# Context read as two halves of 77 rows, its 128-row layout loaded later, first expert loads two groups later, last squares in another order

## The chip, the core and the metric

The kernel runs on one core of a Trainium2 chip. The core has five engines that run on their own: TensorE (PE in the profile; its weight loads are PEld), VectorE (DVE), ScalarE (ACT), GpSimd (POOL) and SyncE (SP), and 16 DMA engines that all of their transfers share. The metric is device time in microseconds (us), from start to end of one execution; the median of several executions is compared.

## The reference, cut to what matters

`x` is 2 × 2048 tokens of 512 numbers, `ctx` is 2 × 154 context rows of 512 numbers. First every context row is aligned to the tokens by dynamic time warping, then a mixture of eight experts (two for each token) is added.

```
D = sqrt(max(|ctx_i|^2 + |xn_j|^2 - 2 ctx_i . xn_j, 0))      # 154 x 2048 for each batch, xn = layernorm(x)
R[i, j] = D[i, j] + min(R[i-1, j], R[i, j-1], R[i-1, j-1])
path = backtrack(R)                                          # from the last cell to the first
x = x + tanh(g_xattn) * sum of the ctx rows that the path puts on token j
logits = layernorm(x) @ gate_w.T;  two best experts of 8, softmax over the two
x = x + tanh(g_ffn) * sum_e w_e * (layernorm(x) @ expert_w[e].T)
```

## The kernel before

The work has stages that follow one another on the clock.

**Distances (to 80 us).** The 4096 tokens are eight groups of 512 (`NG`, in the order `ORDER`), each a load of 1 MB. PE runs, group by group: the transposes of a group's tokens (`transposes(i)`, line 1459, 16 of them), the products of tokens and context (`products(i)`, line 1472, 16), and the turning back of the squared distances of the group before (`turned_back(i)`, line 1482, 8). ACT copies the transposes out (line 1219), takes the roots of the variances (`roots`, lines 1182 and 1185), and for each of 16 units (`distances(u)`: a group and one of two halves of 77 context rows) a clipping pass (line 1229) and a square root (line 1238). DVE takes the statistics of each group (`stats(i)`, lines 733 and 736) and scales the products into squared distances (`squares_by_token`, line 754). SP's queue issues the loads and writes each unit's rows to DRAM (line 447), from where a skewed read (`chunk`, line 457) brings them back, eight steps of the recurrence at a time.

**What starts it.** The products need the context centred and transposed (`aT`, 154 columns and 8 of the gate). In the kernel before the context comes in as `am`, its rows 0 to 127, and `ar`, rows 128 to 153 (three copies, 96 partitions, because a later stage wants them so; POOL first zeroes these). DVE centres each part (`ctx_centred(r)`, lines 714, 717 and 720), PE transposes it (`context(n)`, line 1433), ACT writes it scaled by -2 into `aT` (lines 1194 and 1195). PE's own order is: ten warming products, the gate's transposes, `context` of `am`, `transposes(0)`, `context` of `ar`, `transposes(1)`, `products(0)`, `context_norms` (lines 1441 and 1442).

```
for n in range(B): context(n)
transposes(0)
for n in range(B, 2 * B): context(n)
transposes(1)
```

SP's queue holds `am`, the first token group, the three `ar`, then the other seven groups, then five writes of padding. Two loads of one number each, copied to 128 partitions (`gates`, lines 1176 and 1177), stand on ACT's queue.

**Recurrence (68 to 155 us).** DVE runs 108 steps (`step(s)`, lines 826, 827, 830, 836 and 839), one wave of all 128 lanes each. Step 8 is the first that needs `chunk(1)`, and with it the last units' distances. Between steps 0 to 4 DVE does the squares of the last group, then the clipping of the last two units (`last_squares_by_row`, line 770), which ACT takes the root of. Beside the steps PE adds up the tables of moves and transposes the experts' weights, the first two of which ACT's queue loads at group 2 (line 1261).

**Then**: the way back through the tables (DVE, to 235 us), the alignment and gating, and 78 tiles of expert products on PE (to the end).

## Time and profile before

| | us |
|---|---|
| median of 3 runs | 624.5 (623.51 to 625.67) |
| the profiled execution | 623.45 |
| its span, first to last instruction | 621.6 |
| PE busy in the span | 468.9 (75%) |
| DVE busy | 286.5 (46%) |
| ACT busy | 241.4 (39%) |
| POOL busy | 237.3 (38%) |
| mean granted TensorE clock | 0.870 of 2.4 GHz |

The profiled execution is 1.85 us longer than its span (start and end lie around it), and 1.05 us under the median. The busy shares are means over stages with different limits: what matters for an edit is which wait ends last in its stage.

### The profile page before, as it was taken

The numbers are of one execution on the slowest core, as the hardware profiler recorded it, in microseconds if no ns is written. First come the engines' busy times: TensorE is split into PE (matmuls) and PEld (weight loads), VectorE is DVE, ScalarE is ACT, GpSimd is POOL, SyncE is SP. The second block draws the span as 40 slices with busy tenths as digits, with TensorE's granted clock in tenths as the row PEclk, the third lists the DMA queues.
The fourth block names the chain that finished last, engine by engine and source line by source line (L and its number), as shares of the span: only waits on it lengthen the run. The fifth ranks groups of instructions, "written<-read, shape, count | busy, mean of one in ns | idle before, by whom it ended". The sixth has DMA issues, their size and how long they took to land.

```text
span 621.6 us, 7820 instructions
## 1 busy us (share of the span) xinstructions
PE 468.9 (75%) x2118; PEld 276.3 (44%) x2118; DVE 286.5 (46%) x1522; ACT 241.4 (39%) x449; POOL 237.3 (38%) x228
## 2 busy tenths in 40 slices
PE   5999667567100001828999999999999999999994
PEld 5999644344100001315445544444444444444441
DVE  4878989999988885999861400000000000000000
ACT  4477685444400000484779322222222333333331
POOL 5900230000000000004432456676567667666853
PEclk9899877977555555776999999999999999999998
DMA  8962269710051004376878957787787778678875
GB/s 253 391 221 74 70 153 251 188 27 1 0 202 69 1 1 141 124 283 214 272 191 245 283 98 134 136 160 135 120 162 133 134 141 153 113 140 153 147 125 67
DMA packets 56108, 91.78 MB, mean 148 GB/s; under 512 B 19263, under 2 KB 19263, under 8 KB 55907
## 3 DMA queue, kind: packets, MB, share of 16 engines
q0 software_dynamic: 18016, 43.00, 37.5%
q1 hardware_dynamic: 33523, 39.88, 19.5%
q10 hardware_dynamic: 4528, 8.41, 4.2%
q8 instruction: 19, 0.31, 0.2%
q14 instruction: 22, 0.18, 0.1%
HBM read 50.05 MB, written 41.21 MB: 147 GB/s over the span
## 4 chain that ended last, share of the span: by engine, by line
PE 59%; DVE 31%; DMA 4%; issue 4%; ACT 1%; POOL 0%; SPq 0%; POOLq 0%; ACTq 0%; DVEq 0%
PE psum L1694 40%; DVE met L923 5%; PE psum L1679 5%; PE psum L1472 5%; DVE waves L836 5%; DVE tokens L926 3%; DVE tokens L861 3%; DVE shf L827 2%; PE psum L1459 2%; DVE tokens L839 2%; DVE tokens L985 2%; PE psum L1621 2%; DVE tokens L830 2%; DMA ar<-in_ctx_dram 1%; DVE waves L826 1%
## 5 line engine op out<-in xcount | busy, mean ns | idle before, releaser
L1694 PE MATMUL psum<-big,tokens 128*128 x624 | 280.6, 593 | 0.3 <-ACT tokens L1393 0.3
L1694 PEld LDWEIGHTS psum<-big,tokens 128*128 128x128 f32 x624 | 112.5, 190 | 112.9 <-issue 112.9
L637 POOL DMA_INDIRECT tokens<-x_rows,gather_ids x78 | 79.1, 1014 | 45.7 <-issue 21.3
L650 POOL DMA_INDIRECT out_dram<-work,add_ids x40 | 63.2, 1580 | 53.6 <-DMA out_dram<-work,add_ids 26.3
L650 POOL DMA_INDIRECT out_dram<-prow,add_ids x38 | 59.9, 1577 | 45.9 <-DMA out_dram<-prow,add_ids 11.9
L657 POOL DMA_DIRECT2D out_dram<-tokens x2 | 1.8, 912 | 172.3 <-DVE tokens L985 172.3
L1403 ACT ACTIVATE work<-psum,tile_shares 128x512 f32<-128x512 f32 x40 | 27.5, 686 | 99.4 <-PE psum L1694 93.5
L1403 ACT ACTIVATE prow<-psum,tile_shares 128x512 f32<-128x512 f32 x38 | 26.1, 686 | 92.1 <-PE psum L1694 92.1
L1364 ACT ACTIVATE stage<-tokens,nm 128x512 f32<-128x512 f32 x32 | 21.7, 713 | 96.8 <-DVE tokens L985 96.7
L1679 PEld LDWEIGHTS psum<-ident,tokens 128*128 128x128 f32 x312 | 39.0, 143 | 39.0 <-issue 33.7
L1590 PE MATMUL psum<-side,work 128*128 128x2 f32 x8 | 1.9, 356 | 70.9 <-DVE work L944 70.9
L1393 ACT COPY tokens<-psum 128x512 f32<-128x512 f32 x78 | 45.0, 579 | 12.2 <-PE psum L1679 12.2
L1679 PE MATMUL psum<-ident,tokens 128*128 128x128 f32 x312 | 47.3, 275 | 1.3 <-DMA tokens<-x_rows,gather_ids 1.3
L836 DVE TENSOR_TENSOR_SCAN waves<-waves,shf,tokens 128x65 f32<-128x65 f32 x108 | 37.9, 351 | 2.4 <-DMA tokens<-dist_rows 2.4
L1472 PE MATMUL psum<-aT,big 128*128 128x162 f32 x256 | 37.7, 305 | 0.0
L1472 PEld LDWEIGHTS psum<-aT,big 128*128 128x128 f32 x256 | 36.6, 194 | 0.0
L1590 PEld LDWEIGHTS psum<-side,work 128*128 128x128 f32 x8 | 1.8, 327 | 71.0 <-DVE work L944 71.0
L923 DVE SCALAR_TENSOR_TENSOR met<-tokens 128x70 bf16<-128x70 bf16 x108 | 31.5, 292 | 3.8
L1621 PE MATMUL psum<-sm,prow 128*128 128x512 bf16 x96 | 29.1, 415 | 1.4 <-DVE tokens L985 1.4
L826 DVE TENSOR_TENSOR waves<-waves 128x64 f32<-128x64 f32 x108 | 24.3, 225 | 0.1
L985 DVE SCALAR_TENSOR_TENSOR tokens<-psum,tgates,tokens 128x512 f32<-128x512 f32 x32 | 22.3, 743 | 2.5 <-PE psum L1623 2.1
L1350 ACT ACTIVATE aT<-tokens,nm 128x512 f32<-128x512 f32 x32 | 23.0, 719 | 1.1
(320 smaller groups left out, 614.2 us busy)
## 6 DMA issues: line engine op xcount, KB each, us to landing
tokens<-in_x_dram SPq DMA_DIRECT2D x16, 1024.0 KB, 11.1
stage<-in_L_ffn_expert_w_dram ACTq DMA_DIRECT2D x8, 1024.0 KB, 6.2
x_rows<-stage SPq DMA_DIRECT2D x32, 256.0 KB, 2.5
out_dram<-tokens SPq DMA_DIRECT2D x6, 1024.0 KB, 8.1
tokens<-dist_rows SPq DMA_DIRECT2D x52, 64.0 KB, 2.2
dist_rows<-work SPq DMA_DIRECT2D x16, 160.0 KB, 2.0
out_dram<-tokens POOLq DMA_DIRECT2D x2, 1024.0 KB, 5.1
dist_rows<-prow SPq DMA_DIRECT2D x5, 256.0 KB, 10.4
```

What stands on the lines that cost most here:

```text
L637: pool.indirect_dma_start(out=xin[:, n % UX, :], out_offset=None, in_=x2_d[b][:, :], in_offset=bass.IndirectOffsetOnAxis(ap=gids[:, b, j:j ...
L650: pool.indirect_dma_start(out=out_d.rearrange("b t c -> (b t) c"), in_=yout(n), in_offset=None, out_offset=bass.IndirectOffsetOnAxis(ap=ai ...
L826: v.tensor_tensor(mring[:, s % 3, 1:W1], up[:, 0:W], up[:, 1:W1], ALU.min).then_inc(s_min, 1)
L836: v.tensor_tensor_scan(own, mring[:, s % 3, :], dring[:, s // CS % DR, s % CS, :], shf[:, s % 2, 0:1], ALU.min, ALU.add).then_inc(s_row, 1)
L923: v.scalar_tensor_tensor(met[:, :], words[:, s + 1, :], words[:, s + 1, TW - 1:TW], itab[:, s, :], ALU.is_equal, ALU.mult, accum_out=words ...
L985: v.scalar_tensor_tensor(x[:, t, :], psum[:, bank(t), :], tgates[:, 0:1], x[:, t, :], ALU.mult, ALU.add).then_inc(s_x1, 1)
L1393: nc.scalar.copy(xinT[:, n % UX, :, :].rearrange("p c n -> p (c n)"), psum[:, n % UP, :]).then_inc(s_yc, 1)
L1403: nc.scalar.mul(yout(n), psum[:, UP + n % UP, :], scale[:, b, j:j + 1]).then_inc(s_ye, 1)
L1472: ins = nc.tensor.matmul(to, xT[:, c, at + k * P:at + (k + 1) * P], aT[:, b, c, :], start=(c == 0), stop=(c == CH - 1))
L1621: nc.tensor.matmul(psum[:, bank(t), :], pmain[:, b, cols], sm[:, b, j, 0:C], start=(j == 0), stop=False)
L1679: ins = nc.tensor.transpose(psum[:, n % UP, c * P:(c + 1) * P], xin[:, n % UX, c * P:(c + 1) * P], ident[:, :])
L1694: ins = nc.tensor.matmul(psum[:, UP + n % UP, :], xinT[:, n % UX, c, :], expT[:, bass.ds(own, 1), c, :].rearrange("p o d -> p (o d)"), sta ...
```

## The change

The context comes in a second time, and first: two loads of 77 rows of both batches into `ctxh` (part of the buffer that the experts' weights use later). `ctx_centred(h)` and `context(n)` work on these halves, so that both transposed parts have 77 columns, and ACT copies each with one instruction. `am` and `ar`, which later stages still use, are loaded behind the first four token groups; POOL, which splits them into bf16 parts, waits for the loads and no longer for DVE. The matrix that turned the norms of the rest rows is gone, with one of the two products of `context_norms`. The context rows' means, which ACT scaled from `cmv` into the gate's ninth column, now come from four small products in `ctx_gate` with `cmean`, which one more DVE instruction fills. The experts' first loads, and behind them the two gate loads, are issued at group 4 instead of group 2 and the start. The roots of group 7 are taken ahead of the distances of group 5. Of the last two units, ACT clips the first and DVE the second; the last group's squares come after steps 0 and 1 and after step 2, in place of after steps 2 and 4.

```diff
--- before.py
+++ after.py
...
 
         stagef = sb("stage", [P, 2 * GT * C])
         stage = stagef[:, :].rearrange("p (h k c) -> p h k c", h=2, k=GT)
-        ctxc = stage[:, 0, :, :]
+        ctxc = stage[0:H, 0, :, :]
+        ctxh = stage[0:H, 1, :, :]
+        aam = aa[:, 0, :]
+        spare = prow[:, B * T:2 * B * T].bitcast(F32)[:, 2 * GT * SG:]
+        cmean = spare[:, 0:2 * B * G].rearrange("p (h b e) -> p h b e", h=2, b=B)
...
+            for h in range(2):
+                sp.dma_start(ctxh[:, 2 * h:2 * h + 2, :], ctx_d[:, h * H:(h + 1) * H, :].rearrange("b p c -> p b c")).then_inc(
+                    s_ch, 16)
+            for g in ORDER[:4]:
+                sp.dma_start(x[:, GT * g:GT * g + GT, :], x_v[g]).then_inc(s_x[g], 16)
             sp.dma_start(am[:, :, :], ctx_d[:, 0:SM, :].rearrange("b p c -> p b c")).then_inc(s_ctx, 16)
-            for g in ORDER[:1]:
-                sp.dma_start(x[:, GT * g:GT * g + GT, :], x_v[g]).then_inc(s_x[g], 16)
             sp.wait_ge(s_zero, 1)
             for k in range(3):
                 sp.dma_start(ar[32 * k:32 * k + SR, :, :],
                              ctx_d[:, SM:S, :].rearrange("b p c -> p b c")).then_inc(s_ctr, 16)
-            for g in ORDER[1:]:
+            for g in ORDER[4:]:
                 sp.dma_start(x[:, GT * g:GT * g + GT, :], x_v[g]).then_inc(s_x[g], 16)
...
-            def ctx_centred(r):
-                a = am if r == 0 else ar[0:SR3, :, :]
-                n = P if r == 0 else SR3
-                if r == 0:
-                    v.wait_ge(s_ctx, 16)
-                else:
-                    v.wait_ge(s_ctr, 48)
+            def ctx_centred(h):
+                v.wait_ge(s_ch, 32)
                 for b in range(B):
-                    ins = v.bn_stats(cst[0:n, r, b, :], a[:, b, :])
+                    ins = v.bn_stats(cst[0:H, h, b, :], ctxh[:, 2 * h + b, :])
                 link(ins)
                 for b in range(B):
-                    ins = v.bn_aggr(cmv[0:n, r, b, :], cst[0:n, r, b, :])
+                    ins = v.bn_aggr(cmv[0:H, h, b, :], cst[0:H, h, b, :])
                 link(ins)
                 for b in range(B):
-                    ins = v.tensor_scalar(ctxc[0:n, 2 * r + b, :], a[:, b, :], cmv[0:n, r, b, 0:1], None, ALU.subtract)
+                    ins = v.tensor_scalar(ctxc[:, 2 * h + b, :], ctxh[:, 2 * h + b, :], cmv[0:H, h, b, 0:1], None,
+                                          ALU.subtract)
                 ins.then_inc(s_cc, 1)
...
+                v.tensor_scalar(cmean[:, :, :, E], cmv[:, :, :, 0], -2.0, None, ALU.mult).then_inc(s_aam, 1)
...
             def last_squares_by_row():
-                for u in (NU - 2, NU - 1):
-                    b, h, g = UNITS[u]
-                    v.wait_ge(s_d2, u + 1)
-                    v.wait_ge(s_dd, u - 1)
-                    if h:
-                        v.wait_ge(s_aab, 2)
-                    v.tensor_scalar(dsq[0:HP, u % 2, :], psum[0:HP, u % 2, :], (aab if h else aam)[0:HP, b:b + 1], 0.0,
-                                    ALU.add, ALU.max).then_inc(s_dv, 1)
-
+                u = NU - 1
+                b = UNITS[u][0]
+                v.wait_ge(s_d2, u + 1)
+                v.wait_ge(s_dd, u - 1)
+                v.wait_ge(s_aab, 2)
+                v.tensor_scalar(dsq[0:HP, u % 2, :], psum[0:HP, u % 2, :], aab[0:HP, b:b + 1], 0.0,
+                                ALU.add, ALU.max).then_inc(s_dv, 1)
+
+            v.memset(cmean[:, :, :, :], 0.0)
...
-            for s in range(0, 3):
+            for s in range(0, 2):
                 step(s)
             squares_by_token(NG - 1, (0, 1))
-            for s in range(3, 5):
-                step(s)
+            step(2)
             squares_by_token(NG - 1, (2, 3))
             last_squares_by_row()
-            for s in range(5, NS):
+            for s in range(3, NS):
                 step(s)
...
         @block.scalar
         def _(act):
             act.dma_start(gw[:, :], gate_d).then_inc(s_gin, 16)
-            act.dma_start(gates[:, 0:1], bass.AP(gx_d.tensor, gx_d.offset, [[0, P], [1, 1]])).then_inc(s_gates, 16)
-            act.dma_start(gates[:, 1:2], bass.AP(gf_d.tensor, gf_d.offset, [[0, P], [1, 1]])).then_inc(s_gates, 16)
 
...
-                b, r = n % B, n // B
+                b, h = n % B, n // B
                 act.wait_ge(s_aTp, n + 1)
-                lo, cnt = (0, SM) if r == 0 else (SM, SR)
-                got = psum[:, AT[n], 0:CH * cnt].rearrange("p (c i) -> p c i", c=CH)
-                if r == 0:
-                    nc.scalar.mul(aT[:, b, :, 0:H], got[:, :, 0:H], -2.0)
-                nc.scalar.mul(aT[:, b, :, S + H - lo - cnt:S + H - max(lo, H)][:, :, ::-1],
-                              got[:, :, max(lo, H) - lo:cnt], -2.0).then_inc(s_aT, 1)
+                got = psum[:, AT[n], 0:CH * H].rearrange("p (c i) -> p c i", c=CH)
+                rows = aT[:, b, :, h * H:(h + 1) * H]
+                nc.scalar.mul(rows[:, :, ::-1] if h else rows, got, -2.0).then_inc(s_aT, 1)
...
                 b, h, g = UNITS[u]
-                if u < NU - 2:
+                if u < NU - 1:
                     act.wait_ge(s_d2, u + 1)
                     if h:
                         act.wait_ge(s_aab, 2)
                     if u >= 2:
                         act.wait_ge(s_dd, u - 1)
-                    nc.scalar.activation(dsq[0:HP, u % 2, :], psum[0:HP, 6 + u % 2, :], ACT.Relu,
+                    nc.scalar.activation(dsq[0:HP, u % 2, :], psum[0:HP, u % 2 if u == NU - 2 else 6 + u % 2, :], ACT.Relu,
                                          bias=(aab if h else aam)[0:HP, b:b + 1]).then_inc(s_dq, 1)
                     act.wait_ge(s_dq, u + 1)
                 else:
-                    act.wait_ge(s_dv, u + 3 - NU)
+                    act.wait_ge(s_dv, 1)
                 if u >= 2:
...
                     copy(i, c)
                 roots(i - 1)
-                if i == 2:
+                if i == NG - 1:
+                    roots(i)
+                if i == 4:
                     act.wait_ge(s_aTp, 2 * B)
                     for e in range(2):
                         act.dma_start(stage[:, e, :, :], exp_v[e]).then_inc(s_w[e], 16)
+                    for k, gate_value in enumerate((gx_d, gf_d)):
+                        act.dma_start(gates[:, k:k + 1], bass.AP(gate_value.tensor, gate_value.offset,
+                                                                 [[0, P], [1, 1]])).then_inc(s_gates, 16)
                 for h in range(2):
                     distances(2 * (i - 2) + h)
-            roots(NG - 1)
...
                 for to, n, at in ((cgx, P, 320), (cgr, SR3, 352)):
-                    nc.scalar.mul(to[:, :, 0:E], psum[0:n, 3, at:at + B * G].rearrange("p (b e) -> p b e", e=G)[:, :, 0:E],
+                    nc.scalar.mul(to[:, :, :].rearrange("p b e -> p (b e)"), psum[0:n, 3, at:at + B * G],
                                   -0.5).then_inc(s_cgc, 1)
-                for r, (to, n) in enumerate(((cgx, P), (cgr, SR3))):
-                    nc.scalar.mul(to[:, :, E], cmv[0:n, r, :, 0], tgates[0:n, 0:1]).then_inc(s_cgc, 1)
 
...
             def context(n):
-                b, r = n % B, n // B
-                pe.wait_ge(s_cc, r + 1)
+                pe.wait_ge(s_cc, n // B + 1)
                 if n == B:
                     pe.wait_ge(s_gwc, B + 1)
-                cnt = SM if r == 0 else SR
                 for c in range(CH):
-                    ins = nc.tensor.transpose(psum[:, AT[n], c * cnt:(c + 1) * cnt], ctxc[0:cnt, n, c * P:(c + 1) * P],
-                                              ident[0:cnt, 0:cnt])
+                    ins = nc.tensor.transpose(psum[:, AT[n], c * H:(c + 1) * H], ctxc[:, n, c * P:(c + 1) * P],
+                                              ident[0:H, 0:H])
                 ins.then_inc(s_aTp, 1)
...
-                nc.tensor.matmul(psum[0:HP, 7, P:P + B], turnm[:, :], aam, start=True, stop=False)
-                nc.tensor.matmul(psum[0:HP, 7, P:P + B], turnr[0:SR, :], aar, start=False, stop=True).then_inc(s_aab, 1)
+                nc.tensor.matmul(psum[0:HP, 7, P:P + B], turn_h[0:H, :], aa[0:H, 1, :], start=True, stop=True).then_inc(s_aab, 1)
...
                     for h in range(2):
                         for c in range(CH):
                             rows = aT[:, b, c, 0:H] if h == 0 else aT[:, b, c, H:S][:, ::-1]
-                            ins = nc.tensor.matmul(psum[0:G, 3, b * S + h * H:b * S + (h + 1) * H], gwT[:, c, :], rows,
-                                                   start=(c == 0), stop=(c == CH - 1))
+                            nc.tensor.matmul(psum[0:G, 3, b * S + h * H:b * S + (h + 1) * H], gwT[:, c, :], rows,
+                                             start=(c == 0), stop=False)
+                        ins = nc.tensor.matmul(psum[0:G, 3, b * S + h * H:b * S + (h + 1) * H], cmean[0:H, h, b, :],
+                                               ident[0:H, 0:H], start=False, stop=True)
                 ins.then_inc(s_cg, 1)
...
-            pe.wait_ge(s_dq, NU - 2)
-            pe.wait_ge(s_dv, 2)
+            pe.wait_ge(s_dq, NU - 1)
+            pe.wait_ge(s_dv, 1)
+            pe.wait_ge(s_aam, 2)
...
```

PE's first instructions. `stage` is the buffer of centred context rows, `tokens` the token groups, `aT,big` the products. Before:

```order
L1433 MATMUL psum<-ident,stage 128x128 x8
L1459 MATMUL psum<-ident,tokens 128x128 x16
L1433 MATMUL psum<-ident,stage 128x26 x8
L1459 MATMUL psum<-ident,tokens 128x128 x16
L1472 MATMUL psum<-aT,big 128x162 x16
L1441 MATMUL psum<-ctx_norms,waves 80x2
L1442 MATMUL psum<-ctx_norms,waves 80x2
```

After:

```order
L1430 MATMUL psum<-ident,stage 128x77 x8
L1455 MATMUL psum<-ident,tokens 128x128 x16
L1430 MATMUL psum<-ident,stage 128x77 x8
L1455 MATMUL psum<-ident,tokens 128x128 x16
L1468 MATMUL psum<-aT,big 128x162 x16
L1438 MATMUL psum<-ctx_norms,waves 80x2
```

The order is the same; the two context pieces are 77 columns wide each, and one product of the norms is gone.

SP's queue at the start, as a difference:

```order
-L429 DMA am<-in_ctx_dram 128x2x512
-L431 DMA tokens<-in_x_dram 128x4x512
-L434 DMA ar<-in_ctx_dram 26x2x512 x3
-L437 DMA tokens<-in_x_dram 128x4x512 x7
+L434 DMA stage<-in_ctx_dram 77x2x512 x2
+L437 DMA tokens<-in_x_dram 128x4x512 x4
+L438 DMA am<-in_ctx_dram 128x2x512
+L441 DMA ar<-in_ctx_dram 26x2x512 x3
+L444 DMA tokens<-in_x_dram 128x4x512 x4
```

The two halves lead, and `am` and `ar` moved behind the fourth group.

DVE at the end of the distances, after the change (`prow` are squares by token, `work` the clipped unit, `waves` and `shf` the steps):

```order
L842 TENSOR_TENSOR tokens<-waves 128x64
L757 TENSOR_SCALAR prow<-psum,inverse_roots 128x162
L764 COPY x_gate<-psum 128x8
L757 TENSOR_SCALAR prow<-psum,inverse_roots 128x162
L764 COPY x_gate<-psum 128x8
L772 TENSOR_SCALAR work<-psum,aab 80x512
L829 TENSOR_TENSOR waves<-waves 128x64
```

Three steps stand ahead of these squares in place of five, and one clipping behind them in place of two.

## Rows read from the trace of the kernel before

**Rows 1.** Chain of waits in order of time: start us, us, what; to the recurrence

```profile
2.73 9.10 DMA ar<-in_ctx_dram
...
15.05 2.67 PE psum L1459 x16
17.72 5.30 PE psum L1472 x32
23.33 1.90 PE psum L1459 x16
25.23 4.42 PE psum L1472 x32
...
73.13 0.65 PE psum L1482 x4
...
75.24 0.64 ACT work L1238
75.89 2.22 DMA dist_rows<-work
78.14 1.96 DMA tokens<-dist_rows
80.12 0.35 DVE waves L836
```

**Rows 2.** Windows of 2 us: PE, PEld, DVE, ACT, POOL busy, PE clock, DMA share, GB/s

```profile
4.00:6.00 2.00, 2.00 (x12) 2.00 (x12) 1.71 (x5) 1.30 (x3) 0.00 (x0) 1.00 0.69 199
6.00:8.00 2.00, 1.89 (x17) 1.51 (x15) 0.70 (x2) 0.88 (x5) 1.23 (x1) 1.00 0.74 203
...
16.00:18.00 2.00, 2.00 (x11) 2.00 (x10) 2.00 (x4) 1.57 (x4) 1.92 (x2) 0.50 1.05 387
```

**Rows 3.** SP's loads of token group 0 (L431) and of the next group (L437)

```profile
L431 SPq DMA_DIRECT2D tokens<-in_x_dram x1: 456/456/456, 1.3 to 1.3; - x1
DMA to landing us min/median/max: 9.1/9.1/9.1
...
L437 SPq DMA_DIRECT2D tokens<-in_x_dram x1: 601/601/601, 3.2 to 3.2; - x1
DMA to landing us min/median/max: 11.1/11.1/11.1
```

**Rows 4.** DMA packets between 5 and 7 us

```profile
DMA packets 279, 0.33 MB, mean 164 GB/s; under 512 B 119, under 2 KB 119, under 8 KB 279
```

**Rows 5.** Timeline of the start: start us, us, engine, line, operation

```profile
4.22 1.28 DVE L714 BATCH_NORM_STATS2 ctx_stats<-am 128x6 f32<-128x512 f32 x2 [0.80 <-DMA am<-in_ctx_dram]
...
5.82 0.88 DVE L720 TENSOR_SCALAR stage<-am,ctx_moments 128x512 f32<-128x512 f32 x2
...
6.79 1.09 PE L1433 MATMUL psum<-ident,stage 128*128 128x128 f32 x8
...
14.38 0.67 PE L1433 MATMUL psum<-ident,stage 26*128 26x26 f32 x8 [1.94 <-DVE stage L720]
...
21.12 0.17 DVE L744 RECIPROCAL inverse_roots<-roots 128x8 f32<-128x8 f32 x1
```

**Rows 6.** Timeline at the moved expert loads and at group 4's distances

```profile
26.24 1.07 ACTq L1261 DMA_DIRECT2D stage<-in_L_ffn_expert_w_dram  x2
...
44.19 0.68 ACT L1229 ACTIVATE work<-psum,ctx_norms 80x512 f32<-80x512 f32 x1 [1.77 <-PE psum L1482]
```

**Rows 7.** Timeline of the last squares

```profile
68.62 2.37 PE L1472 MATMUL psum<-aT,big 128*128 128x162 f32 x16
...
73.13 1.12 PE L1482 MATMUL psum<-ident,prow 128*80 128x128 f32 x8 [2.13 <-DVE prow L754]
73.80 0.75 DVE L770 TENSOR_SCALAR work<-psum,ctx_norms 80x512 f32<-80x512 f32 x1 [0.66 <-PE psum L1482]
```

**Rows 8.** Waits up to 130 us: engine, line, waited for: us in total, times, longest

```profile
POOL tokens L585 <- DVE mv L736: 32.7, 1, 32.7
...
DVE waves L836 <- DMA tokens<-dist_rows: 2.4, 1, 2.4
```

More of the change, by code:

```diff
@@ L276, in flamingo_block @@
         s_x = [sem(f"x_in{g}") for g in range(NG)]
+        s_ch = sem("ctx_halves_in")
         s_ctx = sem("ctx_in")
@@ L408, in flamingo_block @@
         right = [max(q - 1, 0) for q in range(NB)]
-        CONSTS = 15
+        CONSTS = 14
         AHEADS = 5
@@ L515, in _ @@
             pool.wait_ge(s_big, 1)
-            for a in (turnm, turnr, flips, last):
+            for a in (turn_h, flips, last):
                 nc.gpsimd.memset(a[:, :], 0.0).then_inc(s_pc, 1)
@@ L533, in _ @@
                            allow_small_or_imprecise_dtypes=True).then_inc(s_const, 1)
-            pool.wait_ge(s_pc, 6)
-            nc.gpsimd.affine_select(out=turnm[:, :], in_=turnm[:, :], compare_op=ALU.not_equal, fill=1.0,
-                                    base=1 - S, pattern=[[1, HP]], channel_multiplier=1).then_inc(s_const, 1)
-            nc.gpsimd.affine_select(out=turnr[:, :], in_=turnr[:, :], compare_op=ALU.not_equal, fill=1.0,
-                                    base=1 - SR, pattern=[[1, HP]], channel_multiplier=1).then_inc(s_const, 1)
+            pool.wait_ge(s_pc, 5)
+            nc.gpsimd.affine_select(out=turn_h[:, :], in_=turn_h[:, :], compare_op=ALU.not_equal, fill=1.0,
+                                    base=1 - H, pattern=[[1, HP]], channel_multiplier=1).then_inc(s_const, 1)
             for b in range(B):
@@ L557, in _ @@
                            allow_small_or_imprecise_dtypes=True).then_inc(s_late, 1)
-            nc.gpsimd.memset(gwT[:, :, E], 1.0 / C).then_inc(s_late, 1)
-            pool.wait_ge(s_cc, 2)
+            nc.gpsimd.memset(gwT[:, :, E], 0.0).then_inc(s_late, 1)
+            pool.wait_ge(s_ctx, 16)
+            pool.wait_ge(s_ctr, 48)
             n = 0
```

7 lines of the change are left out of this document (3 added, 4 removed).

## The prediction

> **What bounds the kernel now.** I read the chain of waits in order of time first. Up to 80 us it has three pieces. It begins with the loads of the context's rest rows `ar`: 9.10 us, until 11.85 [rows 1]; only then can DVE centre them. From 14.38, when PE gets the centred rows [rows 5], the chain stays on PE: the second group's transposes at 15.05, the first products at 17.72, and then a round for each group of transposes (1.90 us), products (4.42 us) and a turning back. The third piece begins when PE turns the last squares back at 73.13; it goes through ACT's root at 75.24, a write of 2.22 us and a read of 1.96 us to step 8 of the recurrence at 80.12, for which DVE has waited 2.4 us [rows 1, 8]. From there to the end the change alters nothing that lies on the chain. So it can save what it takes off the start of PE's run, and what it takes off the piece from 73.13 to 80.12.
>
> The windows show two more things. DMA moves only 199 and 203 GB/s between 4 and 8 us, where 387 is reached at 16 us; and TensorE's clock is at 0.50 (1.2 GHz) from 16 us on, after PE had stood idle for parts of 8 to 14 us [rows 2]. The products that ran then took 5.30 us, the next ones 4.42 [rows 1].
>
> All sums are made against the profiled execution, 623.45 us; the median of the runs shown is 1.05 us above it, and the forecast is put against that median.
>
> **Part 1, the context as halves.** The first context load lands when DVE stops waiting, at 4.22 [rows 5], with 512 KB. The halves are 616 KB. The 104 KB more are 0.3 us at 387 GB/s and 0.5 us at 200; that gives 4.5 us at best. No row has a load of 77 rows, so that it may be spread worse than 128 rows: for the other end I add the whole 1.35 us that 512 KB need at 387 GB/s, which is 6.0. I take 5.0, near the better end, since the load of 128 rows is the nearest row. DVE needs 2.48 us for a part (4.22 to 5.82 plus 0.88) [rows 5], which I keep for 77 partitions, as each lane works on the same 512 columns. Both halves are centred at 5.0 + 4.96 = 10.0. PE's eight transposes took 0.67 us at 26 columns and 1.09 at 128 [rows 5]; at 77 they take 0.88.
>
> The Trainium skill (DMA: Bandwidth & Descriptors, "Why a DMA increments its semaphore by 16 and not by 1") states that a load is split over the largest number of engines up to 16 that divides its slowest dimension, which is 11 for 77, and thus speaks against halves of 77. By it each of 11 engines would bring 28 rows, an estimate of 5.2 us for the landing in place of 5.0, and the sum would be the same, as the next paragraph leaves 0.2 us of room. No row before shows it.
>
> **Part 2, the token groups.** Group 0 landed at 1.3 + 9.1 = 10.4 and the next one at 3.2 + 11.1 = 14.3 [rows 3]. Two things change ahead of them. `ar`, 312 KB, goes behind, and the halves are 104 KB more than `am`: 208 KB less ahead of the second group, 0.54 us at 387 GB/s, and 104 KB more ahead of group 0, 0.27 us. And the two gate loads go: of 279 packets between 5 and 7 us, 119 were under 512 bytes [rows 4], and those are theirs. What the rate lacked of 387 between 4 and 8 us is 2 × (1 − 199/387) + 2 × (1 − 203/387) = 1.9 us. Between nothing and this lies what their going returns (a slow start of the DMA engines would stay); more is possible too, since the rate was also low until 10 us. I take 1.9, because the packets stand just in that stretch. So group 0 lands at 8.8 and the second at 11.9, between 11.9 and 13.8.
>
> PE then: transposes of group 0 from 8.8 to 10.8; second context half to 11.7 (centred at 10.0, so it doesn't wait); transposes of the second group from 11.9 to 13.8. They ended at 17.72 before: **3.9 us**. DVE can follow: it began the first squares at 21.12 [rows 5], 6.7 us behind the centred rest rows, which is now 16.7, ahead of the first products' end at 18.2.
>
> **Part 3, the clock.** With PE idle for 1 us near 7.5 and hardly after that, I expect 2.4 GHz through the first products: 4.42 in place of 5.30, **0.9 us**. If the clock falls all the same, this term is 0, and the transposes, counted at 1.90 in part 2, may take their old 2.67 [rows 1], which makes it −0.8. One norm product less: between the products' end, 23.02, and 23.33 lie two of them, so **0.1 us**.
>
> **Part 4, last squares.** The last products end at 68.62 + 2.37 = 70.99, and PE then waits 2.13 us for DVE's squares [rows 7], which stood behind two more steps. With those steps moved behind, the squares of the last quarter follow the products at once: 0.3 us of latency and 0.44 us for one, so PE turns back at 71.75, 1.4 us sooner. Then DVE clipped one unit after the other, 0.75 us each [rows 7], and the second root began at 75.24 [rows 1]. Now ACT clips the first unit in 0.68 [rows 6] from 72.4 and takes its root in 0.64 to 73.7, while DVE clips the second from 72.9 to 73.65. The second root begins at 73.75: **1.5 us** sooner in all, and write, read and step 8 follow. The two steps moved behind are covered: from the last clip to step 8 lie 4.9 us, of which three steps and the start of a fourth filled 2.5 and the wait 2.4 [rows 1, 8]; five steps fill 4.2 at most. If the cover were gone, each step would cost 0.8.
>
> **What costs nothing, and why.** The expert and gate loads at group 4 take ACT's queue 1.07 us [rows 6] and about as much again; ACT stands idle for 1.77 us there [rows 6], and PE wants its next result, the copies, a round later. Where the cover is too short the excess delays that group's distances only. `am` and `ar` land some 4 us later, and POOL's splitting with them; behind it POOL waited 32.7 us [rows 8]. Groups 4 to 7 stand behind 824 KB more in SP's queue, 2.1 us, but PE uses a group in over 6.3 us and DMA brings it in 2.7. The four products with `cmean` and the two ACT instructions less lie beside the recurrence, where DVE sets the pace. The roots of group 7 ahead of group 5's distances take 0.5 us of ACT and come sooner than needed.
>
> **Sum.** 3.9 + 0.9 + 0.1 + 1.5 = 6.4 us. 623.45 − 6.4 = 617.05 for an execution like the profiled one, and 624.5 − 6.4 = **618.1** against the median.
>
> **Rivals.**
> - *The tokens stay late* (0.14): the low rate was the engines' start and not the gate loads, the second group lands at 13.8, its transposes end at 15.7. Then part 2 is worth 2.0 and the time is 620.0. For it: a slow rise of the engines would look the same. Against: the small packets stand in that stretch.
> - *The clock falls all the same* (0.10): 0.9 to 1.7 us are lost, 619.0 to 619.8.
> - *The last part gives nothing* (0.06): the last unit waits for an earlier write or for ACT, 619.6.
> - *All three together* (0.06): only 2.0 + 0.1 are left, 622.4, about the bound of no change.
> - *Slower* (0.04): the 77 rows aren't spread, and one engine reads all 308 rows of 2 KB. At a sixteenth of 387 GB/s a row takes 0.085 us, so they land at 2.85 (4.2 less 1.35) + 26.1 = 28.9; with DVE's 4.96, 0.88 and 1.9, the second transposes end at 36.6 in place of 17.72. 18.9 less 2.5 from the other terms is 16.4 us more, 640.9. It decides when the halves land after 12.6 us, that is with one or two engines. Against it: 26 rows were loaded without any such delay in sight (`ar` landed 1.5 us behind group 0).
>
> **Numbers.** The forecast has 0.60. A measurement of this kernel can tell about 0.3%, 1.9 us, from no change. Forecast and the first three rivals are faster than that: 0.90; the fourth is within it: 0.06; the last is slower: 0.04. The range takes in the first three rivals and, at its lower end, 1.5 us for the spread of runs and a start that gets more back: 616.6 to 621.0.
>
> **What would show it.** Right: DVE starts on the halves near 5 us, the second group's transposes end near 13.8, PE's clock shows 1.00 in the windows from 8 to 22, the first products take near 4.4 us, the third group's transposes start near 18.4 in place of 23.33; PE waits 0.8 us in place of 2.13 for the last squares; step 8's scan comes 6.4 us sooner, near 73.7, still behind a wait of about 1 us for DMA. Wrong: a landing of the halves behind 6 us, PE idle before the second group's transposes, a clock at 0.5 there, or a distance between step 8 and the end that has changed by over 1 us.

## The result and the profile after

The changed kernel takes 620.54 us (median of 10 runs, 619.68 to 622.94), the kernel before 624.01 (10 runs, 621.35 to 625.67). The ratio is 0.996, 95% interval 0.9941 to 0.9978: faster by 1.4 to 3.7 us (the two medians alone lie 3.5 apart), where 6.4 were forecast. The profiled execution takes 620.15, its span is 618.3 against 621.6.

The chain of waits after (start us, us, what), the rows that answer to [rows 1]:

```profile
1.65 8.58 DMA tokens<-in_x_dram
10.27 3.53 PE psum L1455 x16
13.79 0.64 PE psum L1430 x8
14.44 1.75 PE psum L1455 x16
16.18 4.42 PE psum L1468 x32
20.68 1.81 PE psum L1455 x16
...
29.99 7.75 DMA dist_rows<-work
...
41.81 0.52 ACTq L1260
42.35 0.53 ACTq L1262
42.91 0.62 ACTq L1262
...
73.07 2.11 DMA dist_rows<-work
75.20 2.00 DMA tokens<-dist_rows
77.22 0.35 DVE waves L839
```

Read three marks in it. The third group's transposes start at 20.68, 2.65 us sooner than before. Step 8's scan starts at 77.22, 2.90 sooner than 80.12. So the start brought 2.65 and all the rest only 0.25, although the last part brought its 1.5: something between 20 and 64 us took 1.2 back. From step 8 to the end of the span it is 541.1 us against 541.5 before, no change. Two kinds of row are new on the chain: a write of 7.75 us and three issues on ACT's queue. Before, the chain stayed on PE in that stretch.

The windows of the start (columns as in [rows 2]):

```profile
2.00:4.00 2.00, 1.53 (x7) 1.53 (x8) 0.80 (x19) 1.28 (x3) 0.29 (x1) 1.00 0.59 202
4.00:6.00 2.00, 2.00 (x11) 2.00 (x11) 0.00 (x0) 1.08 (x3) 0.00 (x0) 1.00 0.83 222
6.00:8.00 2.00, 1.44 (x10) 1.12 (x8) 1.83 (x5) 0.36 (x3) 0.00 (x0) 1.00 1.02 353
8.00:10.00 2.00, 0.75 (x8) 0.60 (x8) 1.97 (x6) 0.75 (x2) 1.36 (x1) 1.00 1.05 409
10.00:12.00 2.00, 1.73 (x9) 1.73 (x10) 1.90 (x8) 0.59 (x1) 1.94 (x12) 0.62 1.05 390
12.00:14.00 2.00, 2.00 (x13) 2.00 (x12) 2.00 (x4) 1.34 (x3) 1.57 (x11) 0.53 1.06 389
```

DMA moves 353 GB/s from 6 us on and 409 from 8, where in the kernel before it was still at 294 from 10 to 12 us:

```profile
10.00:12.00 2.00, 1.53 (x14) 1.53 (x15) 0.15 (x1) 0.84 (x2) 1.57 (x10) 1.00 1.03 294
```

But from 2 to 6 us it moves only 202 and 222 GB/s now. PE is busy for 0.75 us of the two from 8 to 10, and then its clock is down at 0.5 (1.2 GHz) for most of 10 to 14 us: the clock fell earlier than before (the 0.50 of [rows 2] stood at 16 to 18), now on the transposes of group 0, which take 3.53 us.

The timeline, from the start to the last squares:

```profile
6.10 1.28 DVE L715 BATCH_NORM_STATS2 ctx_stats<-stage 77x6 f32<-77x512 f32 x2 [2.63 <-DMA stage<-in_ctx_dram]
...
37.35 0.63 ACT L1235 ACTIVATE work<-work 80x512 f32<-80x512 f32 x1 [2.25 <-DMA dist_rows<-work]
...
41.37 0.95 ACTq L1260 DMA_DIRECT2D stage<-in_L_ffn_expert_w_dram  x2
...
51.19 0.63 ACT L1235 ACTIVATE work<-work 80x512 f32<-80x512 f32 x1 [2.02 <-DMA dist_rows<-work]
...
58.72 4.65 PE L1468 MATMUL psum<-aT,big 128*128 128x162 f32 x32 [1.06 <-DVE x_gate L760]
...
70.51 1.07 PE L1478 MATMUL psum<-ident,prow 128*80 128x128 f32 x8 [0.97 <-DVE prow L757]
```

The brackets tell the story of the middle. ACT's root writes into `work`, which has two buffers, so it waits until the write of two units earlier has left: 2.25 and 2.02 us. Before, such waits came to 0.4 us in this stretch. The delay reaches PE at 58.72, which waits 1.06 us for DVE, and DVE was late by ACT's roots. At the end PE waits 0.97 us for the last squares in place of 2.13 [rows 7].

The padding writes (L448) and the units' writes (L454) of SP's queue:

```profile
L448 SPq DMA_DIRECT2D dist_rows<-prow x5: 421/422/2957, 21.2 to 25.8; - x5
...
DMA to landing us min/median/max: 8.9/9.4/11.2
...
L454 SPq DMA_DIRECT2D dist_rows<-work x16: 303/304/315, 28.7 to 73.1; - x16
...
DMA to landing us min/median/max: 2.0/2.0/8.5
```

A unit's write lands after 2.0 us as a rule, but the first ones, issued at 28.7 and 30.0, took 8.5 and 7.7 us: they stand behind the last token groups and the five padding writes. Before, they were issued at 31.5 and 32.7 and took 6.6 and 6.3. So the lead of PE goes into a queue that has not moved: the writes land at 37.2 and 37.7 after, at 38.1 and 39.0 before.

### The profile page after: what moved, and what is told of

Read it like the earlier page. It is cut to its first block, busy times and chain, and to the rows that moved or that the text cites. A ratio compares the mean times of both kernels' runs of the same rounds, so it can differ in the third digit from the quotient of the medians.

```text
span 618.3 us, 7831 instructions
## 1 busy us (share of the span) xinstructions
PE 470.4 (76%) x2124; PEld 277.6 (45%) x2124; DVE 285.5 (46%) x1523; ACT 241.6 (39%) x446; POOL 237.3 (38%) x226
## 4 chain that ended last, share of the span: by engine, by line
PE 55%; DVE 31%; DMA 6%; issue 4%; ACT 3%; ACTq 0%; SPq 0%; POOL 0%; POOLq 0%; DVEq 0%
PE psum L1693 41%; PE psum L1678 5%; DVE met L925 5%; DVE waves L839 4%; DVE tokens L928 3%; DVE tokens L863 3%; PE psum L1468 2%; DMA dist_rows<-work 2%; DVE shf L830 2%; DVE tokens L842 2%; DVE tokens L987 2%; PE psum L1620 2%; DVE tokens L833 2%; DMA tokens<-in_x_dram 1%; DMA tokens<-x_rows,gather_ids 1%
## 5 line engine op out<-in xcount | busy, mean ns | idle before, releaser
L839 DVE TENSOR_TENSOR_SCAN waves<-waves,shf,tokens 128x65 f32<-128x65 f32 x108 | 37.7, 349 | 0.9 <-DMA tokens<-dist_rows 0.9
L925 DVE SCALAR_TENSOR_TENSOR met<-tokens 128x70 bf16<-128x70 bf16 x108 | 31.5, 292 | 3.8
L1620 PE MATMUL psum<-sm,prow 128*128 128x512 bf16 x96 | 30.6, 433 | 1.4 <-DVE tokens L987 1.4
```

The source lines that it names most:

```text
L839: v.tensor_tensor_scan(own, mring[:, s % 3, :], dring[:, s // CS % DR, s % CS, :], shf[:, s % 2, 0:1], ALU.min, ALU.add).then_inc(s_row, 1)
L925: v.scalar_tensor_tensor(met[:, :], words[:, s + 1, :], words[:, s + 1, TW - 1:TW], itab[:, s, :], ALU.is_equal, ALU.mult, accum_out=words ...
L1620: nc.tensor.matmul(psum[:, bank(t), :], pmain[:, b, cols], sm[:, b, j, 0:C], start=(j == 0), stop=False)
```

## The experiments

All runs are compared with the kernel before on the same chip. "Third" is the start of the third group's transposes and "scan" that of step 8, both by the chain of waits of the profiled execution; "between" is their distance. The last part shortens it by 1.45 us, from 56.79 to 55.34; what a kernel has above 55.3 is lead given back. Each mark is from one execution, and the start varies: before and e1 have the same start, and their third groups come at 23.33 and 25.34. The distance between the marks is free of that difference.

| run | third | scan | between | median us (runs) | ratio to before (95%) |
|---|---|---|---|---|---|
| before | 23.33 | 80.12 | 56.8 | 624.01 (10) | |
| after | 20.68 | 77.22 | 56.5 | 620.54 (10) | 0.9960 (0.9941 to 0.9978) |
| e1_tail_only | 25.34 | 80.64 | 55.3 | 622.31 (12) | 0.9971 (0.9955 to 0.9987) |
| e2_clock_fill | 18.92 | 76.89 | 58.0 | 621.64 (12) | 0.9964 (0.9948 to 0.9981) |
| e3_gates_first | 21.98 | 77.20 | 55.2 | 621.39 (12) | 0.9969 (0.9953 to 0.9986) |
| e4_issues_on_sp | 20.05 | 75.26 | 55.2 | 621.07 (10) | 0.9952 (0.9935 to 0.9968) |
| e5_spread | 21.40 | 79.08 | 57.7 | 623.7 (12) | 0.9985 (0.9968 to 1.0003) |
| e6_pads_later | 20.34 | 76.10 | 55.8 | 619.49 (6) | 0.9926 (0.9902 to 0.9950) |
| e7_fill_and_sp | 19.01 | 75.10 | 56.1 | 619.83 (6) | 0.9932 (0.9913 to 0.9951) |
| e8_all | 20.44 | 75.69 | 55.3 | 618.93 (6) | 0.9909 (0.9890 to 0.9927) |
| e9_no_split | 18.89 | 74.15 | 55.3 | 617.8 (5) | 0.9888 (0.9872 to 0.9905) |
| e10_pads_fill | 18.99 | 74.85 | 55.9 | 618.35 (5) | 0.9898 (0.9881 to 0.9914) |

**The last part alone (e1_tail_only).** The kernel before, with only the order of steps and last squares, the clipping shared by ACT and DVE, and the roots of group 7 taken earlier. In DVE's order:

```diff
-            for s in range(0, 3):
+            for s in range(0, 2):
                 step(s)
             squares_by_token(NG - 1, (0, 1))
-            for s in range(3, 5):
-                step(s)
+            step(2)
             squares_by_token(NG - 1, (2, 3))
             last_squares_by_row()
-            for s in range(5, NS):
+            for s in range(3, NS):
                 step(s)
```

> The kernel before with the change's last part alone (order of the last squares and steps, ACT clips the first of the last two units, roots of group 7 earlier); the start and the loads are those of before. If this part gave its 1.5 us and the start gave the rest: step 8's scan starts at 80.12 - 1.5 = 78.6 us, PE waits about 0.8 us in place of 2.13 for the last squares, time 1.2 to 1.8 us under before. Rival: the part only works once the rest has moved; then the scan stays at 80.1.

```profile
15.92 3.61 PE psum L1458 x16
```

```profile
73.70 1.07 PE L1481 MATMUL psum<-ident,prow 128*80 128x128 f32 x8 [0.70 <-DVE prow L754]
...
80.64 0.35 DVE L835 TENSOR_TENSOR_SCAN waves<-waves,shf,tokens 128x65 f32<-128x65 f32 x1 [1.09 <-DMA tokens<-dist_rows]
```

The timeline (second fence) shows PE's wait for the last squares at 0.70 in place of 2.13, and DVE's at step 8 at 1.09 in place of 2.4. The ratio, 0.9971, is 1.8 us (0.8 to 2.8 by its interval). The distance between the marks went from 56.8 to 55.3, the 1.5 us of the term. The scan itself stands later than before because this execution's start was late: its third group came at 25.34, 2 us later than before. `ar` landed 0.5 us later, and the rest lies in PE's work behind it, the second group's transposes above all, which took 3.61 us (first fence) in place of 2.67 [rows 1]. The windows show the clock at 0.50 from 16 to 20 us.

**The clock (e2_clock_fill).** After, with six products on PE whose results nobody uses: three behind the gate, three behind the first context half.

```diff
             gate()
+            for _ in range(3):
+                nc.tensor.matmul(psum[:, 3, 0:P], ident[:, :], ident[:, :], start=True, stop=True)
             for n in range(B):
                 context(n)
+            for _ in range(3):
+                nc.tensor.matmul(psum[:, 3, 0:P], ident[:, :], ident[:, :], start=True, stop=True)
             transposes(0)
```

> The changed kernel with six more warming products of PE (into PSUM that the next transposes overwrite), three behind the gate's transposes and three behind the first context half, to fill PE's idle stretches at 7.4 to 8.6 and 9.4 to 10.3 us. Theory (PE's idling there is what let the clock fall to 1.2 GHz at 11 to 13.5 us and stretched group 0's transposes from 1.95 to 3.53 us): the clock stays at 1.00, the transposes take under 2.2 us and the second group's end at 14.6 to 14.9 in place of 16.18, now held by that group's landing at 12.9. But the lead is given back later if the writes of the first units hold ACT: step 8's scan moves by under 0.4 us from 77.2. If nothing behind holds it, it moves by 1.3 us or more. Rival: the clock falls whatever PE does there; transposes stay near 3.5 us.

Its chain, then its waits from 20 to 66 us:

```profile
9.68 0.71 PE psum L1491 x6
10.40 1.75 PE psum L1455 x16
...
12.68 1.75 PE psum L1455 x16
```

```profile
ACT work L1235 <- DMA dist_rows<-work: 4.8, 2, 3.3
```

With PE kept busy the clock stayed at 1.00, group 0's transposes took 1.75 us instead of 3.53, and the third group's start came 1.8 us sooner. Next to nothing of that arrived: the scan is 0.33 us sooner, the ratio that of the kernel after. ACT's waits for unit writes grew from 4.3 to 4.8 us. The products have a price, too: the second three stand between the context half and group 0's transposes on the chain and take 0.71 us. Both losses are real, and the second hides the first.

**The gate loads back at the start (e3_gates_first).**

```diff
             act.dma_start(gw[:, :], gate_d).then_inc(s_gin, 16)
+            act.dma_start(gates[:, 0:1], bass.AP(gx_d.tensor, gx_d.offset, [[0, P], [1, 1]])).then_inc(s_gates, 16)
+            act.dma_start(gates[:, 1:2], bass.AP(gf_d.tensor, gf_d.offset, [[0, P], [1, 1]])).then_inc(s_gates, 16)
...
-                    for k, gate_value in enumerate((gx_d, gf_d)):
-                        act.dma_start(gates[:, k:k + 1], bass.AP(gate_value.tensor, gate_value.offset,
-                                                                 [[0, P], [1, 1]])).then_inc(s_gates, 16)
```

> The changed kernel with the two gate loads at the start again, as in before. Theory of the prediction (their 4-byte packets slow DMA): group 0 lands later than 10.2 us, by 1 to 2 us, and the second group later than 12.9 by as much, window rates between 6 and 10 us fall from 353 and 409 to about 200 to 270 GB/s. Rival (the first loads are slow whatever stands beside them): landings within 0.3 us of the changed kernel. ACT's issues at group 4 are 1.15 us shorter then, so if those cost time there, part of it comes back.

Its windows, and its loads of the first four token groups:

```profile
4.00:6.00 2.00, 2.00 (x12) 2.00 (x12) 0.13 (x1) 1.24 (x3) 0.00 (x0) 1.00 0.56 144
6.00:8.00 2.00, 0.88 (x9) 0.66 (x8) 1.93 (x6) 0.36 (x3) 0.00 (x0) 1.00 0.68 205
```

```profile
L437 SPq DMA_DIRECT2D tokens<-in_x_dram x4: 402/590/2687, 1.6 to 3.4; - x4
DMA to landing us min/median/max: 9.0/12.7/17.2
```

The gate loads do cost bandwidth: 144 and 205 GB/s against 222 and 353. The fourth group lands at 3.4 + 17.2 = 20.6 in place of 18.8. Group 0 lands at 10.6 against 10.2, and the second at 13.3 against 12.9, which would leave only 0.4 us of it ahead of the loads that PE waits for. But the kernel after's execution was a late one. Six runs (e2, e4, e6, e7, e9, e10) have the same loads ahead of these groups, and in them group 0 landed at 8.8 to 9.3 us and the second group at 11.5 to 12.0. Group 0 in e9, as an example:

```profile
L437 SPq DMA_DIRECT2D tokens<-in_x_dram x1: 403/403/403, 1.6 to 1.6; - x1
DMA to landing us min/median/max: 7.2/7.2/7.2
```

Against these, e3 is 1.3 to 1.8 us late. One execution of each doesn't settle where between 0.4 and 1.8 the price lies. The third group's transposes come 1.3 us later than in the kernel after, for group 0's took 3.67 us and the context half and the second group's ran slowly too (clock 0.50 until 16). Still the scan stands at 77.20: from the third group on nothing is given back. A lead that is 1.3 us smaller, on an ACT with two issues less, meets no wait that reaches PE; which of the two does it, this run doesn't separate.

**The loads issued from SP (e4_issues_on_sp).** The expert and gate loads go from ACT's queue to SP's, behind unit 3's write; the lines at group 4 are gone from ACT.

```diff
             for u in range(NU // 2):
                 distances_out(u)
+                if u == 3:
+                    sp.wait_ge(s_aTp, 2 * B)
+                    for e in range(2):
+                        sp.dma_start(stage[:, e, :, :], exp_v[e]).then_inc(s_w[e], 16)
+                    for k, gate_value in enumerate((gx_d, gf_d)):
+                        sp.dma_start(gates[:, k:k + 1], bass.AP(gate_value.tensor, gate_value.offset,
+                                                                [[0, P], [1, 1]])).then_inc(s_gates, 16)
```

> The changed kernel with the two expert loads and the two gate loads issued from SP's queue behind unit 3's write, in place of ACT's queue at group 4. Theory (ACT was held twice at groups 3 and 4, by the wait of 2.25 us for unit 0's write and by 2.2 us of issuing, and the two together push DVE's squares and constants until PE waits 1.1 us before group 7's products): without the issues PE doesn't wait there, that stretch starts 0.8 to 1.3 us sooner than at 58.7, and step 8's scan moves to 76.0 to 76.5 us. Rival (the write's wait alone or DVE's own work holds it): 58.7 and 77.2 stay within 0.3 us.

The scan came at 75.26 and the distance is 55.2: nothing is given back of a lead of 3.3 us. (Of the 2.0 us against the kernel after, 0.6 come from this execution's sooner start, which the edit doesn't touch.) PE has no wait from 20 to 66 us. ACT's waits for writes are still 4.1 us, but without the issues there is room for them. The ratio, 0.9952, shows less than the 2 us of the scan, and its interval overlaps that of the kernel after. In this profiled execution the time from step 8 to the end is 543.7 us in place of 541.1, in code that is the same; for the middle the marks are the finer measure.

**64 and 13 rows in place of 77 (e5_spread).**

```diff
             for h in range(2):
-                sp.dma_start(ctxh[:, 2 * h:2 * h + 2, :], ctx_d[:, h * H:(h + 1) * H, :].rearrange("b p c -> p b c")).then_inc(
-                    s_ch, 16)
+                for p0, p1 in ((0, 64), (64, H)):
+                    sp.dma_start(ctxh[p0:p1, 2 * h:2 * h + 2, :],
+                                 ctx_d[:, h * H + p0:h * H + p1, :].rearrange("b p c -> p b c")).then_inc(s_ch, 16)
```

> The changed kernel with each half loaded as 64 rows and 13 rows (four loads in place of two; nothing else). Theory (a load of 77 rows runs on 11 of the 16 DMA engines, so each of these brings 28 rows; DMA share 0.59 at 2 to 4 us): with 64 and 13 each engine brings 20 or fewer, the halves land 0.7 us or more ahead of the 6.1 to 6.6 us of the three runs so far, at 5.2 to 5.7, and the rate between 2 and 6 us rises to 260 GB/s or more. Rival (a slow start of DMA, whatever the split): they land at 6 us or later, and SP's two issues more (0.8 us) make group 0 later. Step 8's scan within 0.5 us of 77.2 in either case, as a lead at the start is given back later.

Its windows, then its timeline:

```profile
2.00:4.00 2.00, 1.53 (x7) 1.53 (x8) 0.80 (x20) 1.93 (x5) 0.29 (x1) 1.00 0.66 180
4.00:6.00 2.00, 2.00 (x11) 2.00 (x11) 0.00 (x0) 0.40 (x1) 0.00 (x0) 1.00 0.69 204
```

```profile
6.15 1.28 DVE L716 BATCH_NORM_STATS2 ctx_stats<-stage 77x6 f32<-77x512 f32 x2 [2.69 <-DMA stage<-in_ctx_dram]
...
10.51 3.68 PE L1456 MATMUL psum<-ident,tokens 128*128 128x128 f32 x16 [0.54 <-DMA tokens<-in_x_dram]
```

The first window of the kernel before, whose 128 rows lead:

```profile
2.00:4.00 2.00, 1.53 (x7) 1.53 (x8) 0.80 (x19) 1.61 (x3) 0.29 (x1) 1.00 0.95 289
```

The halves land at 6.15, as with 77 rows (6.10), at 180 and 204 GB/s, where the 128 rows came at 289. The Trainium skill (DMA: Bandwidth & Descriptors, "Why a DMA increments its semaphore by 16 and not by 1") would have 77 rows on 11 engines and 64 on 16. The DMA share of 0.59 from 2 to 4 us in the kernel after agrees with it as far as it goes (11 of 16 are 0.69), but 0.66 with 64 rows came with no higher rate and no sooner landing, so no run here shows that this split sets it. The second group landed at 13.3, later than in any run with two loads and no gate loads (11.5 to 12.9). 2.3 us are given back, with 5.9 us of waits of ACT for unit writes; why it is more than in the kernel after, whose lead was larger, is open.

Group 0's transposes took 3.68 us, as slow as in the kernel after, although the windows of this run show the clock at 1.00 there. The trace's record of the clock begins only at 15 us in this run, so that this 1.00 is no reading; by the duration, the clock was low here as well.

**The padding writes later (e6_pads_later).** The five padding writes stand behind unit 3's write in SP's queue.

```diff
-            sp.wait_ge(s_big, 1)
-            for k in range(2 * B + 1):
-                sp.dma_start(dist_d[k * SEG:k * SEG + PAD, :], bigtile[:, :]).then_inc(s_pad, 16)
-
             for u in range(NU // 2):
                 distances_out(u)
+                if u == 3:
+                    sp.wait_ge(s_big, 1)
+                    for k in range(2 * B + 1):
+                        sp.dma_start(dist_d[k * SEG:k * SEG + PAD, :], bigtile[:, :]).then_inc(s_pad, 16)
```

> The changed kernel with the five padding writes behind the writes of units 0 to 3 in SP's queue. Theory (units 0 and 1 are written behind 1.3 MB of padding and the loads of groups 4 to 7, landing after 8.5 and 7.7 us; ACT waits 2.25 us for that before unit 2's root): they land 3 us sooner, and that wait goes. What that brings: if the wait and ACT's 2.2 us of issuing are each enough to keep ACT late, PE's wait before group 7's products falls from 1.1 us to 0 to 0.5 and step 8's scan comes 0.5 to 1.1 us sooner. Rival (issuing alone holds ACT): less than 0.3 us.

Its waits, and its unit writes:

```profile
ACT work L1235 <- DMA dist_rows<-work: 0.5, 1, 0.5
```

```profile
DMA to landing us min/median/max: 2.0/2.0/5.6
```

The slowest unit write lands after 5.6 us in place of 8.5, and ACT waits 0.5 us in all in place of 4.3. PE has no wait in the middle, and 0.4 us of the lead of this run is given back. The ratio, 0.9926, is the lowest of any single edit, but its interval overlaps those of e4 and, just, of the kernel after.

**Filling and issues on SP (e7_fill_and_sp)**: the edits of e2 and of e4 together.

> The changed kernel with PE's idle stretches filled (as in the run with the fill alone) and the expert and gate loads issued from SP's queue (as in the run with that alone). If the lead at the start is given back only through ACT's issuing, both gains stay: group 2's transposes start at 18.8 to 19.0 and step 8's scan at 73.9 to 74.4 us. Rival (the write's wait alone gives the rest back): the scan comes at 74.9 to 75.5, as with the issues on SP alone, with PE waiting about 1 us before the products of group 6 or 7.

The rival was right: ACT's waits for unit writes are 5.1 us (3.8 the longest), PE waits 0.8 us, and the scan comes at 75.10, no sooner than in e4 with its late start. A lead of 4.3 us needs the padding out of the way.

**All edits and the split (e8_all)**: the edits of e2, e5 and e6, and that of e4 with `u == 5` in place of `u == 3`.

> All together: fill, halves as 64 and 13 rows, padding behind unit 3's write, expert and gate loads from SP's queue behind unit 5's write. The theory gives group 2's transposes at 18.3 to 18.8, no wait of PE until the last squares, step 8's scan at 73.4 to 74.2 us, and a time 1 to 3 us under the changed kernel's. Rival: a write or chunk read now stands behind the padding or the expert loads and takes 1 us or more of it back, scan at 75 or later.

No wait is left in the middle, but the start is late: PE waits 0.40 us for group 0 and 0.91 for the second group, and the third comes at 20.44. The next run is the same without the split and starts 1.5 us sooner. The split is the likely cause: with it SP issues group 0 at 3.5 us in place of 1.6, and the second group landed at 13.9 here and 13.3 in e5, against 11.5 to 12.9 without it. One execution of each is too little to put all of the 1.5 us down to it.

**All edits, halves of 77 rows (e9_no_split).** As e8, without the split. The last lines of its edit:

```diff
+                if u == 5:
+                    sp.wait_ge(s_aTp, 2 * B)
+                    for e in range(2):
+                        sp.dma_start(stage[:, e, :, :], exp_v[e]).then_inc(s_w[e], 16)
```

> The kernel after with three edits at once: six filling products on PE (their results are not used), the padding writes behind unit 3's write, and the expert and gate loads issued from SP behind unit 5's write; the context halves stay two loads of 77 rows. It is the run with all edits without its split into 64 and 13 rows. If the failed steps were the clock and the lead given back, and the split only cost two more issues ahead of the tokens, the clock stays at 1.00, group 0 lands between 8.8 and 9.4, the second group's transposes end near 13.9 (13.0 if the DMA engines start fast), the third group's start near 18.5 in place of 20.68, no wait of PE's or ACT's over 1 us follows before 70 us, and step 8's scan comes 55.4 us behind the third group's transposes, near 73.9 in place of 77.22. The time is then 3.3 us under the kernel after, a ratio near 0.990 of the kernel before. Rival: the split was what let group 2 and later come in time, or the tokens are late whatever stands ahead; then the third group's transposes start at 20 or later, the scan at 75.4 or later, and the ratio is no better than 0.9926, which moving the padding alone gave.

Its chain of waits:

```profile
1.27 5.08 DMA stage<-in_ctx_dram
...
10.37 1.75 PE psum L1455 x16
...
18.89 1.80 PE psum L1455 x16
...
55.88 4.42 PE psum L1468 x32
...
74.15 0.36 DVE waves L846
```

From 18.89 to 60.3 the chain is PE alone, one round behind the other, and the distance is 55.3: nothing is given back. The scan is 6.0 us sooner than before. The median is 617.8, the ratio 0.9888: 5.9 to 8.0 us faster than before, and apart from the kernel after by their intervals. Its start is held by the halves, which land at 6.35, and by the second three filling products; group 0 has been there since 8.8.

**Filling and padding, issues still on ACT (e10_pads_fill).** The edits of e2 and e6 together.

> The kernel after with the six filling products and the padding writes behind unit 3's write; the expert and gate loads stay on ACT's queue at group 4. If the clock costs 1.6 us, the writes behind the padding most of the lead given back, and ACT's issues the rest (about 1 us), the clock stays at 1.00, the third group's transposes start near 18.6, some 0.5 to 1 us is given back between 40 and 50 us at ACT's issues and the step-8 scan comes 55.9 us behind the third group's transposes, near 74.5; the ratio is near 0.991. Rival: the fuller lead ends on the writes anyway, as it did with filling and issues on SP (scan at 75.10): then ACT waits for unit writes 3 us or more in all, and the scan comes at 75.1 or later with a ratio near 0.993.

Its chain:

```profile
37.94 0.97 ACTq L1260
38.94 1.26 ACTq L1262
40.23 0.69 ACTq L1262
```

The distance is 55.9 us, 0.6 more than in e9: that is what the issues on ACT's queue cost once the writes no longer hold it. These three took 3.0 us here.

## Why the prediction was wrong

The direction was right and the size was not: 6.4 us were forecast, 2.9 reached step 8. Of the 3.5 us that are missing, 2.3 were lost at the start and 1.2 in the middle. Point by point:

- **Part 1, halves at 5.0. This term failed.** They landed at 6.10, beyond the other end of 6.0, and between 5.87 and 6.87 over the runs. The term took the 128 rows' landing and added only the bytes. But from 2 to 4 us those rows came at 289 GB/s, at a DMA share of 0.95, in the window of the kernel before, and the halves at 202 and 0.59, the split ones at 180 and 0.66. So loads of fewer rows start more slowly here. That it is the number of engines is not shown, since e5 gained nothing; the cause is open. In the kernel after group 0 landed later still and hid it. Where group 0 came in time the halves held the start: in e4 they landed at 6.55, PE transposed the first at 9.11 and began group 0 at 9.99, 1.2 us behind the forecast's 8.8.
- **Part 2, tokens and gates, 3.9 us.** In the profiled execution group 0 landed at 10.2 and not 8.8, the second group at 12.9, within its bounds. In the six other runs with the same loads ahead they landed at 8.8 to 9.3 and 11.5 to 12.0, so the forecast of 8.8 and 11.9 holds there. Why this one execution was late is open: from 2 to 10 us DMA moved 2.37 MB in it against 2.41 in e9. The gate loads' price was near the 1.9 us assumed for the fourth group (1.8 us later in e3); for the first two it lies between 0.4 and 1.8. The second transposes end at 16.18 and not 13.8: 1.5 us by group 0's landing, 1.5 by the clock, less 0.6 because the context half was quicker, the second group's transposes too, and that group was not waited for.
- **Part 3, the clock. This step failed.** The forecast saw PE idle for 1 us near 7.5 and hardly after that, and expected 2.4 GHz. PE was busy for only 0.75 of 2 us from 8 to 10, since halves and group 0 were late, and the clock was down when the transposes came. In the runs without filling products, group 0's transposes took 2.91 to 3.68 us (the kernel after, e3, e4, e5, e6), in those with them 1.75 where the chain shows them (e2, e7, e9, e10). The 0.9 us of the products did come (4.42), because the low stretch had moved ahead of them; it took 1.8 us from the transposes instead (3.53 against 1.75). The rival "the clock falls all the same", with a chance of 0.10, had the fall but not its place: it priced the products at their old 5.30 and the transposes at 2.67 at most. The norm product that went was worth 0.2 and not 0.1.
- **What costs nothing. This step failed too, by 1.2 us.** It put ACT's issues at about 2.1 us against 1.77 idle and took the excess for a delay of that group alone. They took 2.1 from 41.37 on, as counted, but the 1.77 us of room were no longer there: a second wait had used them up beforehand, the root's for the unit writes, which the forecast never priced. It looked at what the bytes ahead do to the token groups and not at the small writes behind them in the queue. (It counted 824 KB more ahead of groups 4 to 7; `am` and `ar` stood ahead of them before as well, so the halves' 616 KB are what was added.) e4, e6, e7, e10 and e9 separate the two: with the padding moved alone 0.4 us is given back, with the issues moved alone none at a lead of 3.3 us but 0.8 at 4.3, and with both moved none.
- **Part 4, 1.5 us. Right**: 1.45 in the kernel after, 1.5 by the distance in e1, and 1.8 (0.8 to 2.8) by e1's ratio.
- **The end.** The distance from step 8 to the end was to stay within 1 us, and did (541.1 and 541.5). In e10 it is 544.3 and in e6 540.7, with the same code there, so a single execution is no measure of 1 us there.

The rivals were each priced alone, or all three together with the last part failing. What happened is a mix that no case held, a late start and a low clock with a last part that worked, and with a new loss on top. That the median of 620.5 lies beside the 620.0 of "the tokens stay late" is luck: that case has the clock at 1.00 and nothing given back. The forecast start of 18.4 is reached within 0.5 to 0.6 us by the runs with filling products and halves of 77 rows (18.89 to 19.01); the forecast time is reached by e9, with three edits more (filling products, padding and loads moved).

## What to carry to other kernels

A lead won at the start is kept only if every queue that it will run into has moved as well: follow the first waits of the middle (here the writes behind the loads and five paddings) before a gain at the start is booked in full. When loads are made to land sooner, count PE's idle time up to the new landing: here the low clock moved from the first products to group 0's transposes, and six products that nobody reads took it away, for 1.2 to 1.9 us of transposes against 0.7 us of their own on the chain. One profiled execution measures a start to 1 or 2 us only; several with the same start tell more. A sum of gains along a chain needs a case in which one link fails and the others hold.

## What the runs showed of the hardware

- A low clock moved with PE's idle time: at 0.50 from 16 to 18 us before, at 0.53 from 12 to 14 in the kernel after, at 0.50 from 10 to 16 in e3, from 10 to 12 in e4 and e6, and from 16 to 20 in e1. It stood at 1.00 from 8 to 16 us in e2, e7, e8, e9 and e10, whose PE had filling products. Sixteen transposes took 3.53 us in the kernel after and 1.75 in e9.
- Two loads of 4 bytes copied to 128 partitions cost about 46 GB/s from 2 to 12 us (269 GB/s in e3, 315 in the kernel after, 314 in e4, 319 in e9): 460 KB, or 1.2 us at 387 GB/s.
- The landing of the same 1 MB load, group 0, with the same loads ahead of it, varied from 8.8 us (e2, e9) to 10.2 (the kernel after).
- A unit's write, 80 rows of 2 KB, that lands in 2.0 us by the median took 8.5 us behind loads and paddings, and 10.0 in e7.
- The two gate issues on ACT's queue took 0.53 and 0.62 us in the kernel after, but 1.26 and 0.69 in e10, and 1.25 and 0.60 in e6. Both have the padding writes behind unit 3's write, issued from SP's queue within the same few us. That this is the reason is not shown.
